# Graph layers on one core: GpSimd's side work cut from three pieces to two in a chunk, behind x1, with the largest r and the exponentials two chunks later

## What was changed

In a chunk of phase 1 GpSimd takes two pieces, both behind `residual` and `store_x1`: one before `affine` and one after it. The small steps move with them: the exponents stand at the end of the turn of `p = 5`, not `p = 3`. TensorE's spreading matmul, VectorE's two maxima and ScalarE's exponentials move accordingly, the last into chunk 7. `scaled_weights`, which waits for the exponentials, goes behind x1 of chunk 6.

```diff
             for p in range(NC - 1):
                 shrink(p)
-                beside(BESIDE_FIRST + 3 * p + 0)
+                residual(p)
+                store_x1(p)
+                beside(BESIDE_FIRST + 2 * p + 0)
                 if p == NC - 2:
                     scaled_weights()
-                residual(p)
-                store_x1(p)
-                beside(BESIDE_FIRST + 3 * p + 1)
                 affine(p)
-                beside(BESIDE_FIRST + 3 * p + 2)
+                beside(BESIDE_FIRST + 2 * p + 1)
                 load_x(p + 1)
...
-                    if k == 0 and c == NC // 2 + 1:
+                    if k == 3 and c == NC - 1:
                         pe.wait_ge(top_widened, 1)
                         pe.matmul(ps_top, top_wide, ident[:], start=True, stop=True).then_inc(top_spread, 1)
...
-                if c == NC - 2:
-                    steps[7] = exponentials
+                if c == NC - 1:
+                    steps[10] = exponentials
...
-                    if c == NC // 2 and k == 15:
+                    if c == NC - 2 and k == 6:
                         dve.wait_ge(r_ready, 1)
                         v.reduce_max(extreme[:, 0:1], r_col[:], AX_X).then_inc(top_ready, 1)
                         dve.wait_ge(neg_ready, 1)
                         v.transpose(neg_rows, neg_l).then_inc(neg_turned, 1)
-                    if c == NC // 2 + 1 and k == 3:
+                    if c == NC - 1 and k == 6:
                         dve.wait_ge(top_spread, 1)
                         v.reduce_max(extreme[:, 1:2], ps_top, AX_X).then_inc(top_ready, 1)
```

## The program it belongs to

```python
h = relu(layernorm(x))
x_tangent = logmap0(proj(mobius_add(proj(mobius_matvec(weight, h)), hyp_bias)))
s = adj @ x_tangent                       # 4096 x 4096 by 4096 x 128
x = x + expmap0(relu(logmap0(expmap0(s))))      # x1; each map a norm, a tanh or artanh and a scaling of a row
h = relu(layernorm(x))                    # h2
in_fts = context @ W_common.T
left, right = in_fts @ w_left + b_left, in_fts @ w_right + b_right
logits = leaky_relu(left[:, None] + right[None, :], 0.2)
logits = where(adj <= 0, -inf, logits)
x = x + relu(softmax(logits, axis=-1) @ h)
```

## Baseline

| | |
|---|---|
| time, median of 3 runs | 556.22 us (555.71 to 556.75) |
| profiled execution | 554.63 us, span 552.8 us |
| mean granted TensorE clock | 0.965 of full |
| busy: TensorE / VectorE / ScalarE / GpSimd | 480.3 / 447.1 / 314.0 / 271.7 us |
| chain that ended last | TensorE 54%, GpSimd 24%, VectorE 7% |
| GpSimd busy in 113 to 143 us | 27.55 of 30 us |
| GpSimd busy in 226 to 254 us | 12.25 of 28 us |
| TensorE busy in 226 to 254 us | 28.00 of 28 us |

### One profiled run, no edit

The page is one execution under the profiler, slowest core; times in us unless marked ns, Lnnn a source line. Parts: engine busy times, 40 slices in busy tenths (PEclk is TensorE's granted clock), DMA queues, the critical chain, the costliest instruction groups (busy, mean ns, idle before and its releaser), DMA issues.

```text
span 552.8 us, 9390 instructions
## 1 busy us (share of the span) xinstructions
PE 480.3 (87%) x3209; PEld 413.2 (75%) x3209; DVE 447.1 (81%) x907; ACT 314.0 (57%) x466; POOL 271.7 (49%) x348
## 2 busy tenths in 40 slices
PE   1733879999999999999994777899999999999995
PEld 1622758877787788888883556788888888888884
DVE  3997878777787798888888899968788787878763
ACT  1584767748586778686866632535353535353521
POOL 6840899999999675535357996202020202020200
PEclk9985999999999999999997879999999999999998
DMA  7899999999999999998970000110101010101010
GB/s 171 186 234 223 252 300 301 275 280 266 311 289 320 260 332 320 338 293 218 273 194 20 22 18 28 32 40 20 39 18 41 13 46 8 52 2 38 1 39 20
DMA packets 91851, 84.75 MB, mean 153 GB/s; under 512 B 7552, under 2 KB 89728, under 8 KB 91808
## 3 DMA queue, kind: packets, MB, share of 16 engines
q1 hardware_dynamic: 56032, 48.64, 35.4%
q10 hardware_dynamic: 33424, 31.20, 20.5%
q0 software_dynamic: 2352, 4.35, 2.9%
HBM read 79.96 MB, written 4.21 MB: 152 GB/s over the span
## 4 chain that ended last, share of the span: by engine, by line
PE 54%; POOL 24%; DVE 7%; SPq 7%; issue 3%; DMA 3%; ACT 2%; ACTq 0%; POOLq 0%; DVEq 0%
PE ps L749 35%; PE ps L716 19%; POOL mask L501 8%; POOL mask L492 7%; SPq L382 3%; SPq L299 2%; DVE room L1234 2%; DMA mask<-in_L_gnn_context_dram 2%; DVE room L1201 2%; SPq L373 2%; DVE room L1185 1%; POOL out_dram L589 1%; POOL post L559 1%; POOL xk L596 1%; DVE room L1208 1%
## 5 line engine op out<-in xcount | busy, mean ns | idle before, releaser
L716 PE MATMUL ps<-room 128*128 128x256 f32 x1024 | 227.9, 382 | 28.5 <-DVE room L1117 22.7
L749 PE MATMUL ps<-room 128*128 128x258 f16 x2048 | 232.3, 276 | 20.5 <-POOL room L629 15.0
L749 PEld LDWEIGHTS ps<-room 128*128 128x128 fp8e4 x2048 | 200.5, 98 | 52.3 <-issue 16.0
L716 PEld LDWEIGHTS ps<-room 128*128 128x128 f32 x1024 | 193.4, 191 | 60.6 <-DVE room L999 27.5
L871 ACT ACTIVATE mask<-room,constants 128x1024 int8<-128x1024 f32 x128 | 146.1, 1145 | 59.0 <-DVE room L999 56.3
L999 DVE STREAM_TRANSPOSE room<-room 128x512 f32<-128x512 f32 x184 | 124.5, 697 | 19.8 <-PE ps L716 11.2
L643 POOL TENSOR_TENSOR h_room<-h_room 128x512 f32<-128x512 f32 x7 | 8.9, 1275 | 146.3 <-DVE post L1275 146.3
L1201 DVE SCALAR_TENSOR_TENSOR room<-mask,constants,room 128x512 int32<-128x512 int32 x64 | 64.5, 1007 | 10.8 <-ACT room L919 10.8
L919 ACT ACTIVATE room<-relu_u,r_col 128x512 int8<-128x512 f32 x64 | 42.0, 713 | 40.6 <-PE ps L749 40.6
L919 ACT ACTIVATE room<-room,r_col 128x512 int8<-128x512 f32 x62 | 40.9, 712 | 34.5 <-PE ps L749 34.5
L999 DVE STREAM_TRANSPOSE room<-mask 128x512 f32<-128x512 f32 x72 | 48.9, 697 | 8.6 <-PE ps L716 4.2
(11 more groups left out here) (160 smaller groups left out, 343.1 us busy)
## 6 DMA issues: line engine op xcount, KB each, us to landing
room<-in_adj_dram SPq DMA_DIRECT2D x100, 256.0 KB, 7.6
room<-in_adj_dram ACTq DMA_DIRECT2D x84, 256.0 KB, 8.3
mask<-in_adj_dram SPq DMA_DIRECT2D x40, 256.0 KB, 8.1
mask<-in_adj_dram ACTq DMA_DIRECT2D x32, 256.0 KB, 9.0
mask<-in_L_gnn_context_dram SPq DMA_DIRECT2D x16, 256.0 KB, 11.7
xk<-in_x_dram POOLq DMA_DIRECT2D x32, 64.0 KB, 6.4
out_dram<-xk POOLq DMA_DIRECT2D x32, 64.0 KB, 4.8
h_room<-out_dram SPq DMA_DIRECT2D x32, 64.0 KB, 2.4
```

The costliest lines, as they stand in the source:

```text
L716: mm = pe.matmul(acc[parity][:, h], xt[:, tangent_order.index(blocks_of(c, k)[j]), :], turned[:, k % TSLOTS, j * (CH // 2):(j + 1) * (CH / ...
L749: mm = pe.matmul(ps[:, 2 * t + w, 0:GW], part[slot(c, g)][:, kk, t * P:(t + 1) * P], G[w][:, k, :], start=(k == 0), stop=(k == NK - 1))
```

## Forecast, written ahead of the run

The prediction took GpSimd to set the pace in the side-work chunks, and TensorE's 28.07 us a chunk once its turn fits. The 8.4 us excess less about 0.6 us gives 7.8 us gained: 548.4 us, range 547.0 to 552.0.

## Measured

New time over old: 0.9863, so faster.

The kernel with the change takes 548.47 us (median; 548.11 to 550.07), against 556.49 us of the kernel before in the same comparison: ratio 0.9863, 95% interval 0.9839 to 0.9886. That is 8.0 us less; 548.4 us was predicted.

What follows compares the result with a forecast made beforehand.

Steps and rivals of the forecast that it cites:

- the sum: Whole kernel: 8.4 us less about 0.6 us gives a gain of 7.8 us, so 548.4 us.
- main term: Phase 1, chunk 1 to chunk 5: nearly all the excess, 120.65 - 4 x 28.07 = 8.4 us, goes.
- x1 first matters for chunk 0: Chunk 0: taking x1 first brings it forward by 3 us, from 112.6 to about 109.8 us, when VectorE reaches its statistics.
- the 1.9 us: GpSimd's turn: the tanh wait of 1.9 us, now uncovered, counted in a turn of about 26.6 us.
- the late start: After its first eight pieces GpSimd starts 3.4 us late and makes this up at 1.4 us a chunk.
- a turn under 28.07 us is enough: Phase 1 chunks: two pieces make a GpSimd turn of about 26.6 us, under 28.07, so nearly all the excess goes.
- the wait for x1: Side-work chunks before the change: VectorE waits three times for x1 at its statistics, 7.6 us in all.
- 0.6 us taken off for the moved maxima and an unclean first chunk: Phase 1: about 0.6 us of the 8.4 us excess is not gained.
- The late chain of maxima, exponents and the load of x: Chunk 7: tight but in time; the opposing case has phase 2 slip 9 us, to 557.4 us; slower by over 0.2%: 0.03.
- phase 2 was not quite unchanged: Phase 2: claimed to start earlier by the gain of 7.8 us and to be otherwise unchanged.

## Afterwards

### Why the prediction was right, and where its account fell short

**The main cause.** TensorE needs 28.07 us for a chunk, and before the change its four chunks with side work took 120.65 us in place of 112.28, as steps that GpSimd owes to the in-order queues of VectorE and ScalarE came too late. The change removed this by two things together: GpSimd's turn in a chunk (its work from one chunk's powers to the next) holds two pieces of side work and not three, and only one of them, not two, stands ahead of the inverse roots that ScalarE needs for h2. Turns of 29.5 and 31.4 us became a steady 26.65 us with 1.42 us to spare, and TensorE's marker of chunk 5 came 8.43 us earlier. Four kernels that all make x1 first show that neither part does it by itself (excess: what the four chunks took beyond 112.28 us; stalls: TensorE idle behind VectorE in them):

| pieces in a turn | ahead of the inverse roots | excess, us | stalls, us | time, us |
|---|---|---|---|---|
| 3 | 2 | 12.1 | 9.2 | 560.7 |
| 2 | 2 | 12.0 | 6.6 | 562.45 |
| 3 | 1 | 6.8 | 4.0 | 555.24 |
| 2 | 1 (the change) | 0 | 0 | 548.47 |

The kernel before took 556.49 us beside the last of these, 555.53 beside the first and 556.42 beside the other two. From the first row to the third, 1.6, 4.3 and 1.7 us of the excess are matmuls at a lower granted clock after a stall. With two pieces in the turn, one of them ahead of x1 and the other behind the inverse roots, the kernel took 550.35 us, 2.2 us of excess: so much is due to x1 coming first. How the 8.4 us of the kernel before divide between the length of the turn and the place of the inverse roots is not shown: no run kept its three pieces and its place of x1 and moved the inverse roots alone.

**Right: the sum and its main term.** The forecast read the excess of 8.4 us from the marker matmul and held that nearly all would go. It went: 8.43 us. The time, 548.47 us, lies 0.1 us from the forecast of 548.4; that it is so near is partly luck, as the gain was 8.0 us and not 7.8, and the kernel before read 556.49 us in this comparison and not 556.22. That nothing more was to be had is shown too: with the pieces inside the chunks left out altogether the kernel took 548.51 us, a ratio of 0.9865 beside 0.9863 with the change, both to within 0.3%.

**Right: x1 first matters for chunk 0.** GpSimd comes about 3.5 us late out of its first eight pieces (the norms are there at 97.8 us, it starts on them at 101.3). With the first piece back ahead of x1, the first of the four chunks took 30.28 us and not 28.07, and VectorE waited 3.2 us once. The forecast set x1 at 109.8 us; it was done at 106.80 + 1.27 = 108.07, as ScalarE stood ready for the tanh and GpSimd did not wait the 1.9 us in that chunk. The forecast had the late start made up at 1.4 us a chunk; the first turn took 24.9 us and made up 3.2 us of it at once.

**Fell short: that a turn under 28.07 us is enough.** The forecast argued from the length of the turn and from the wait for x1. It did not use a third wait of the kernel before (85 to 200 us), in which ScalarE waited for the inverse roots before it could make h2:

```profile
ACT h_room L848 <- POOL post L582: 6.6, 3, 3.0
```

That wait is a deadline of its own. Of the 5.7 us that TensorE starved, 3.3 us in three stalls (ending at 113.8, 145.1 and 174.6 us) came behind the waits for x1, and 2.5 us in two stalls (ending at 127.2 and 188.1 us) behind this one. With the same two pieces, both ahead of the inverse roots, the kernel took 562.45 us, 14 us more than with one on each side; and x1 first with three pieces, which puts two pieces ahead of the inverse roots, took 560.7 us with 14.8 us of that wait. In the kernel after, the inverse roots of the first turn are ready at 117.3 us and ScalarE takes h2 up at 118.6: 1.3 us of room, and 3.0 us in the next turn. The change works since it keeps both, a turn that fits and a tree placed behind the inverse roots.

**Mis-sized: 0.6 us taken off for the moved maxima and an unclean first chunk.** The first chunk was clean, and of the moved steps only the spreading matmul shows, with 0.2 us. Its line in TensorE's timeline of the kernel before:

```profile
208.12 0.38 PE L725 MATMUL ps<-ident,h_room 128*128 128x128 f32 x2
```

There it stood ahead of chunk 5's marker (210.07 us) and so inside the excess of 8.4 us; in the kernel after it runs at 259.07 us, behind chunk 7's. So it cost nothing new, but the lead of 8.43 us in the marks is 8.21 us when the last sums are turned (292.53 against 284.32). The late chain of maxima, exponents and the load of x held nothing up: the load of x was issued by 265.1 us and x1 took it up at 273.7.

**Not foreseen: phase 2 was not quite unchanged.** Between the two profiled executions the gain is 6.5 us, not 8.2. The last 1760 matmuls took 193.96 us before and 195.62 after:

```profile
352.01 193.96 PE L749 MATMUL ps<-room 128*128 128x258 f16 x1760 [2.25 <-DVE room L1208]
```

```profile
343.82 195.62 PE L748 MATMUL ps<-room 128*128 128x258 f16 x1760 [2.25 <-DVE room L1207]
```

The windows of the five us from their start, first before and then after (columns: stretch, its length, busy time of TensorE, its weight loads, VectorE, ScalarE and GpSimd, granted clock, DMA share, GB/s):

```profile
352.00:357.00 5.00, 4.99 (x46) 4.40 (x47) 5.00 (x8) 1.55 (x3) 1.37 (x1) 1.00 0.25 52
```

```profile
344.00:349.00 5.00, 5.00 (x32) 3.80 (x31) 5.00 (x9) 0.11 (x1) 1.37 (x1) 0.67 0.25 52
```

Both follow a stall of 2.25 us, but one stretch has 32 matmuls at a granted clock of 0.67 and the other 46 at 1.00; at 193.96 / 1760 = 0.11 us a matmul the 14 that are missing are 1.5 us, nearly all of the 1.66. Such a shift is of the size of the spread of each kernel's times (548.11 to 550.07 us after). The medians' gain of 8.0 us is next to the 8.2 of the marks. Whether the shift depends on the kernel or changes from one execution to the next is not shown, as each kernel has one trace: of the five other kernels the one with x1 first and three pieces had 193.96 us too, the rest 195.5 to 195.6.

The Trainium skill, "TensorE: Matmul & The Clock Gate", section "What's actually happening", says that "the default state is throttled, and activity releases the throttle". In the kernel with both of its two pieces ahead of the inverse roots the 6 us after a stall of 3.17 us ran at granted clocks of 0.50 and 0.54, and the matmuls after them at 1.00. The half clock after this stall, and its return while the matmuls ran on, agree with that. A stall of 2.92 us in the kernel with x1 first and all three pieces behind it, two of them ahead of the inverse roots, was followed by a granted clock of 1.00, so a stall's length alone did not settle it here.

### What to carry to other kernels

When an engine does side work between the steps of a pipeline, add up its whole turn and compare it with the pace of the engine that should set it: a few us too many in each turn add up until some queue waits, and with three pieces the two other orders tried here only changed which. Then list every step that another engine's in-order queue waits for, and keep each one's place in the turn ahead of its moment; a turn that fits can still cost 14 us in all, and with a step too late in the turn two pieces lost 12 us over four chunks, as three did. Once both hold, less side work brings nothing more.

### What the runs showed of the hardware that was not expected

A stall of TensorE can cost more than its length. In the kernel with both pieces ahead of the inverse roots (562.45 us), 3.17 us of idle were followed by 6 us at a granted clock near 0.5 and 2.7 us of lost time; with three pieces, one ahead of the inverse roots and two behind them, 3.15 us of idle were followed by 44 matmuls in 11.45 us, which took 9.76 us elsewhere in that kernel. The stalls of 0.9 to 1.3 us in the kernel before left the clock at 1.00. But in the first of these kernels a stall of 1.92 us was followed by 0.63, and with three pieces all behind x1 and two of them ahead of the inverse roots one of 2.92 us by 1.00 and one of 4.28 us by 0.58. Each stall also made the chunk some 0.4 us longer than the stall itself where the clock stayed at 1.00 (1.90 us for 1.52, 3.29 for 2.92, 2.38 for 2.00).
